# Twelve shared units instead of ten behind the last expert group, with the final additions attached two units sooner

**Profiler page.** How to read it: one execution, slowest core, us unless ns; L and a number is a source line. 1 busy time by engine, 2 the same in 40 slices (tenths; PEclk the granted TensorE clock), 3 DMA queues, 4 the chain that set the end, 5 groups by cost and what they waited for, 6 DMA issues and landing times.

```text
span 341.0 us, 9266 instructions
## 1 busy us (share of the span) xinstructions
PE 321.7 (94%) x3059; PEld 307.2 (90%) x3059; DVE 265.1 (78%) x1072; ACT 206.6 (61%) x450; POOL 253.3 (74%) x257
## 2 busy tenths in 40 slices
PE   7899998899999999999999999999999999799974
PEld 7788787789999999999999899999999989699974
DVE  5789997787878778787979797888878776846595
ACT  4789935446566595757476857565696657464210
POOL 5887767457687778688788877887878887877464
PEclk9999999799999999999999999999999999999998
DMA  6999545499898888788988888888878797933797
GB/s 185 353 384 355 144 104 148 155 266 341 193 226 192 213 175 234 152 238 184 230 183 225 172 213 187 207 218 207 202 187 214 164 246 192 229 32 33 191 353 218
DMA packets 60126, 71.15 MB, mean 209 GB/s; under 512 B 14896, under 2 KB 47920, under 8 KB 60080
## 3 DMA queue, kind: packets, MB, share of 16 engines
q1 hardware_dynamic: 42736, 56.47, 53.3%
q0 software_dynamic: 15360, 13.12, 25.2%
q10 hardware_dynamic: 1984, 0.98, 1.0%
HBM read 54.72 MB, written 15.43 MB: 206 GB/s over the span
## 4 chain that ended last, share of the span: by engine, by line
PE 62%; ACT 9%; DMA 9%; DVE 7%; issue 7%; POOL 3%; SPq 1%; DVEq 0%; ACTq 0%; POOLq 0%
PE bank L1430 23%; PE bank L1440 10%; PE bank L1349 8%; PE bank L1363 4%; DMA acc<-ys,idx_g 4%; PE bank L1449 3%; ACT L589 2%; PE bank L1477 2%; DMA shw<-in_shared_w 2%; DMA ew<-in_expert_w 2%; PE bank L1501 2%; POOL gath L525 2%; ACT L702 2%; POOL acc L544 1%; PE bank L1517 1%
## 5 line engine op out<-in xcount | busy, mean ns | idle before, releaser
L544 POOL DMA_INDIRECT acc<-ys,idx_g x64 | 103.2, 1612 | 28.6 <-issue 14.1
L1430 PE MATMUL bank<-xe,ew 128*128 128x160 f32 x768 | 117.6, 303 | 3.9 <-ACT xe L642 2.5
L1430 PEld LDWEIGHTS bank<-xe,ew 128*128 128x128 f32 x768 | 110.0, 192 | 6.7 <-ACT xe L642 3.1
L525 POOL DMA_INDIRECT gath<-xng,idx_g x80 | 80.7, 1009 | 30.4 <-issue 19.5
L617 ACT ACTIVATE si<-bank 128x480 f32<-128x480 f32 (+1 forms) x96 | 52.0, 542 | 62.7 <-PE bank L1430 36.1
L843 DVE TENSOR_TENSOR ac<-si,bank 128x480 f32<-128x480 f32 x64 | 41.7, 651 | 24.7 <-ACT si L617 23.2
L1440 PE MATMUL bank<-ew,ac 128*128 128x128 f32 x384 | 55.1, 280 | 0.0
L1349 PE MATMUL bank<-xT,shw 128*128 128x128 f32 x384 | 50.3, 278 | 3.2 <-DVE acs L834 2.4
L1349 PEld LDWEIGHTS bank<-xT,shw 128*128 128x128 f32 x384 | 46.6, 192 | 3.9 <-issue 2.5
L1440 PEld LDWEIGHTS bank<-ew,ac 128*128 128x128 f32 x384 | 48.5, 192 | 0.8 <-issue 0.2
L659 ACT ACTIVATE ys<-bank,gath 128x128 f32<-128x128 f32 x64 | 23.4, 366 | 17.1 <-PE bank L1440 14.6
(11 more groups left out here) (169 smaller groups left out, 565.7 us busy)
## 6 DMA issues: line engine op xcount, KB each, us to landing
ew<-in_expert_w SPq DMA_DIRECT2D x64, 384.0 KB, 4.2
ew<-in_expert_w SPq DMA_DIRECT2D x64, 192.0 KB, 3.4
ew<-acc SPq DMA_DIRECT2D x8, 512.0 KB, 7.5
xng<-xn SPq DMA_DIRECT2D x8, 256.0 KB, 5.4
acc<-zeros SPq DMA_DIRECT2D x4, 512.0 KB, 5.5
acc<-betas SPq DMA_DIRECT2D x4, 512.0 KB, 3.7
x_sb<-in_x SPq DMA_DIRECT2D x7, 256.0 KB, 7.0
gath<-xng,idx_g POOLq DMA_INDIRECT x80, 4.1
```

The lines of the kernel that those rows point to most:

```text
L525: pool.indirect_dma_start(out=gath[:, p, m, :], out_offset=None, in_=xng, in_offset=bass.IndirectOffsetOnAxis(ap=idx_g[:, g % 5, m:m + 1], ...
L544: pool.indirect_dma_start(out=acc[adds_to[g, m]], out_offset=bass.IndirectOffsetOnAxis(ap=idx, axis=0), in_=src, in_offset=None, compute_o ...
L1430: last = pe.matmul(h_view(n, half_ + 1, CAP)[:, c, :], ew[p][m][:, k * P:(k + 1) * P], xe[:, p, m, :], start=True, stop=True)
```

**Starting point.**

| what | value |
|---|---|
| median of 3 runs (lowest to highest) | 341.19 us (339.12 to 343.14) |
| the profiled execution's own time; its span | 342.83 us; 341.0 us |
| busy share of the span: PE, DVE, ACT, POOL | 94%, 78%, 61%, 74% |
| stretch 268 to 284 us: PE, DVE, ACT, POOL busy of 16.00; DMA share | 15.43, 11.22, 10.47, 12.96; 0.82 |
| stretch 298 to 312.5: the same, of 14.50 | 14.39, 6.91, 8.12, 11.28; 0.39 |
| stretch 312.5 to 329: the same, of 16.50 | 16.23, 11.29, 4.21, 8.92; 0.76 |
| stretch 329 to 341: the same, of 12.00 | 5.17, 8.31, 0.98, 5.80; 0.76 |
| first expert matmul (L1430) of groups 12, 13, 14, 15 | 250.07, 266.59, 281.19, 297.49 us |
| late units' first matmul (L1349) | 312.65 us |
| last expert-output scatter issued | 316.85 us |

**Computes.**

```python
def _swiglu(x, w1, w2):
    h = x @ w1.T
    x1, x2 = jnp.split(h, 2, axis=-1)
    return x1 * jax.nn.silu(x2) @ w2.T

shared_out = _swiglu(x, shared_w1, shared_w2)
...
h = jnp.einsum('ech,efh->ecf', buf, expert_w1)      # buf: gathered rows of 64 experts
x1, x2 = jnp.split(h, 2, axis=-1)
out = jnp.einsum('ecf,ehf->ech', x1 * jax.nn.silu(x2), expert_w2)
y = jnp.where(valid[:, None], out[se, rank] * sw[:, None], 0.0)
combined = jnp.zeros((T, H), x.dtype).at[st].add(y)
return (shared_out + combined).reshape(B, S, H)
...
x = x + attention(xn) + ffn(xn)                     # xn = layernorm(x)
```

**Modification.** The shared units of groups 11 and 12 are taken out of those groups. Twelve units (tiles 20 to 31) instead of ten (22 to 31) stand behind the last group, and group 15 takes tile 19 instead of 21. The additions of the accumulators follow the late units two tiles sooner in number, the two last ones are spread otherwise between the units, a store of tiles 24 to 27 waits for unit 27, and ScalarE's two last stores change places.

```diff
--- before.py
+++ after.py
@@ -28,16 +28,16 @@
     H, DH = 16, D // 16
     EPS_LN, EPS_ATT, EPS_QK = 1e-5, 1e-3, 1e-6
     LOW = -3.0e38
-    BEHIND = 21
+    BEHIND = 19
     RB = 4
     NR = NT // RB
     HALF = NT // 2
     WARM = 18
-    ROUTED, EARLY, LATE = 4, 8, 10
+    ROUTED, EARLY, LATE = 4, 8, 12
     assert NG == B and M * NT == P and P + REST == CAP
 
-    unit = {g: EARLY + g for g in range(NG - 3)}
-    unit[NG - 1] = EARLY + NG - 3
+    unit = {g: EARLY + g for g in range(NG - 5)}
+    unit[NG - 1] = EARLY + NG - 5
     assert EARLY + len(unit) + LATE == NT
 
     pieces = [(0, 8), (8, 16), (16, 24), (24, 28), (28, 32)]
@@ -396,9 +396,13 @@
             acc_landed(1)
             for h in (2, 3, 0, 1):
                 acc_load(1, h)
-            for r in (4, 6, 0):
-                sp.wait_ge(fin_done, finals.index(r) + 1)
-                sp.dma_start(out_n[:, tiles(r), :], x_sb[:, tiles(r), :]).then_inc(out_sem, 16)
+            sp.wait_ge(fin_done, finals.index(4) + 1)
+            sp.dma_start(out_n[:, tiles(4), :], x_sb[:, tiles(4), :]).then_inc(out_sem, 16)
+            sp.wait_ge(fin_done, finals.index(6) + 1)
+            sp.wait_ge(y_done, down_at['s', 27] + 1)
+            sp.dma_start(out_n[:, tiles(6), :], x_sb[:, tiles(6), :]).then_inc(out_sem, 16)
+            sp.wait_ge(fin_done, finals.index(0) + 1)
+            sp.dma_start(out_n[:, tiles(0), :], x_sb[:, tiles(0), :]).then_inc(out_sem, 16)
             sp.wait_ge(fin_pool, 2)
             sp.dma_start(out_n[:, tiles(3), :], x_sb[:, tiles(3), :]).then_inc(out_sem, 16)
             sp.wait_ge(y_done, down_at['s', NT - 1] + 1)
@@ -798,11 +802,10 @@
             act.dma_start(out_n[:, tiles(5), :], x_sb[:, tiles(5), :]).then_inc(out_sem, 16)
             act.wait_ge(fin_pool, 1)
             act.dma_start(out_n[:, tiles(2), :], x_sb[:, tiles(2), :]).then_inc(out_sem, 16)
-            act.wait_ge(fin_done, finals.index(7) + 1)
+            act.wait_ge(fin_done, finals.index(1) + 1)
+            act.dma_start(out_n[:, tiles(1), :], x_sb[:, tiles(1), :]).then_inc(out_sem, 16)
             act.wait_ge(y_done, down_at['s', NT - 2] + 1)
             act.dma_start(out_n[:, NT - RB:NT - 1, :], x_sb[:, NT - RB:NT - 1, :]).then_inc(out_sem, 16)
-            act.wait_ge(fin_done, finals.index(1) + 1)
-            act.dma_start(out_n[:, tiles(1), :], x_sb[:, tiles(1), :]).then_inc(out_sem, 16)
 
         @block.vector
         def _(dve):
@@ -842,7 +845,7 @@
                     dve.wait_ge(a_full, a_at['rest', g - 2] + 1)
                 dve.tensor_tensor(ac[:, g % 2, m, :, :], si[:, n % 2, :, :], h_view(n, 1, CAP), ALU.mult).then_inc(ac_done, 1)
 
-            first_by, second_by = 26, 29
+            first_by, second_by = 24, 27
 
             def shared_add(s):
 
@@ -853,7 +856,7 @@
                 if s >= first_by:
                     dve.wait_ge(first_done, s // RB - 3)
                 if s >= second_by:
-                    dve.wait_ge(fin_done, finals.index(7) + 1)
+                    dve.wait_ge(fin_done, finals.index(s // RB) + 1)
                 where = X if s >= NT - LATE and s % 2 == 1 else Y
                 dve.tensor_tensor(x_sb[:, s, :], x_sb[:, s, :], where[:, 0:P], ALU.add).then_inc(y_done, 1)
 
@@ -1242,34 +1245,38 @@
                 dve.tensor_tensor(x_sb[:, tiles(r), :], x_sb[:, tiles(r), :], acc_back(1, r), ALU.add).then_inc(fin_done, 1)
 
             finish(NG - 2)
-            for s in range(NT - LATE, 25):
+            for s in range(NT - LATE, 23):
                 shared_mul(s)
-                if s == 24:
+                if s == 22:
                     finish(NG - 1)
                 shared_add(s)
+            shared_mul(23)
+            add_first(4, 22)
+            shared_add(23)
+            shared_mul(24)
+            add_first(5, 23)
+            add_first(6, 23)
+            shared_add(24)
             shared_mul(25)
-            add_first(4, 24)
+            add_first(7, 24)
             shared_add(25)
             shared_mul(26)
-            add_first(5, 25)
-            add_first(6, 25)
+            add_second(4, 25)
+            add_second(5, 25)
             shared_add(26)
             shared_mul(27)
-            add_first(7, 26)
+            add_second(6, 26)
             shared_add(27)
             shared_mul(28)
-            add_second(4, 27)
-            add_second(5, 27)
+            add_second(7, 27)
             shared_add(28)
             shared_mul(29)
-            add_second(6, 28)
-            add_second(7, 28)
+            add_second(0, 28)
             shared_mul(30)
-            add_second(0, 28)
+            shared_add(29)
+            add_second(1, 29)
             shared_mul(31)
-            shared_add(29)
             shared_add(30)
-            add_second(1, 30)
             shared_add(31)
 
         @block.tensor
```

**After the run.** New time over old: 1.0097, so slower.

The changed kernel takes 344.3 us (median of 26 runs, 340.32 to 348.06) against 340.89 us (26 runs, 337.72 to 343.65) for the kernel before: a ratio of 1.0097, 95% interval 1.0072 to 1.0122. That is 3.3 to 3.4 us slower; a single execution of either kernel scatters by about 1%, so only the ratio, taken over the fast runs (those within 1.5% of the fastest of their kernel), carries the verdict. The traced executions took 345.62 us (changed, span 343.8) and 342.83 us (before, span 341.0), 1.3 and 1.9 us above their kernels' medians, so differences between the two traces of a few tenths of a microsecond are not firm.

The account below looks back on a forecast made before the run. The prediction saw TensorE and GpSimd's gather and scatter stream as side-by-side limits in groups 11 to 14. Two more late units cost 4.0 us: 4.0 - 0.5 - 0.8 = +2.7, thus 343.9 us, between 340.8 and 346.8.

Parts of the forecast that it names:

- TensorE runs ahead and then waits: Groups 11 to 14: TensorE loses about 4.0 us of work, then waits in group 14 for group 13's scatter to land.
- GpSimd's full stream: Groups 11 to 14: gathers and scatters run nearly without gaps, 16.0 us from group 11's remainder scatter to group 12's.
- The GpSimd limit: Groups 11 to 14: GpSimd's stream, as full as TensorE and not lightened by the change, sets when group 14's copy can run.
- The groups give back 0.5 us: End of group 14: GpSimd's few longer gaps and a shorter scatter landing return 0.5 us, perhaps 1.5.
- Waits among the last units close up, -0.8 us: Behind the last group: waits among the last units, about 1 us, largely close up, counted as -0.8 us.
- the large stall: Behind the last group: the 2.39 us stall caused by the additions stays, and later units run freely at 2.01 us each.
- the additions kept their place: Behind the last group: additions tied to units two sooner stay put in time; the last, at 337.22 before, comes near 340.
- The last store follows as before: End of the kernel: the last store follows the last addition as it did before, with no time gained or lost.

**Why the time came out near the forecast, and which steps did not hold.**

The forecast was 343.9 us, 2.7 above the 341.19 us known then for the kernel before. Measured were 344.3 us against 340.89, and a ratio of 1.0097 (1.0072 to 1.0122): 3.3 to 3.4 us more.

**The main cause.** In groups 11 and 12 the two shared units ran in time in which TensorE would otherwise have waited; behind the last group nothing hides them. With the two units taken out of the groups and put nowhere the time stayed at a ratio of 1.0010 (0.9971 to 1.0049), so the groups give back nothing that can be measured. With the units moved behind the last group and nothing else changed the ratio was 1.0077 (1.0039 to 1.0115), and with the whole change 1.0097: that is the price of two units at 2.01 us each in the open, less what little comes back.

**"TensorE runs ahead and then waits": held in outcome, not in place.** The forecast said that TensorE would gain 4.0 us in groups 11 and 12 and lose most of them by the end of group 14, to a copy that waits for a landed GpSimd scatter. The trace shows it losing them at once: group 11 went from 15.94 to 15.77 us, group 12 from 16.52 to 17.15, and over groups 11 to 13 TensorE's waits name VectorE's S_s (the attention's state, 1.6 us), VectorE's eq (which remainder rows share a token, 1.4 us, all in groups 11 and 12) and ScalarE's copies (0.8 us). With five remainder scatters left out of GpSimd's stream, about 9.5 us of it, the two groups still took 15.77 and 17.02 us. So GpSimd's full stream, correctly read, was not what stopped TensorE there. The step that failed was to take a unit's 2.01 us as freed without asking what else in that group would end the wait: group 13, which has no unit, takes 14.6 us, but groups 11 and 12 also have a routing table, whose first matmul waited 0.72 us for eq in each, and group 12 begins behind a square root with two table loads (1.28 us each) on ScalarE. And a group without a unit runs in another order: eq stands behind the attention's scaling on VectorE, and TensorE goes to the attention's output at once. The forecast did not count that order. It is a part of what ate the freed time: with TensorE's turning and VectorE's eq put forward again in these two groups, and the attention's residual moved to the group's end, group 11 took 14.40 us instead of 15.77.

**The GpSimd limit is real, as the second in line.** With VectorE's and TensorE's work in the two groups reordered so that the waits for S_s and eq go, group 11 fell to 14.40 us, and the time did not move beyond its interval (1.0086 against 1.0097): groups 13 and 14 grew to 16.28 and 16.64 us, and ScalarE waited 8.1 us for landed scatters where it had waited 0.9. With the reorder and five remainder scatters left out together, groups 11 to 14 took 59.4 us instead of 62.6 and the kernel 339.40 us (0.9949); the kernel before with the same lighter stream took 340.15 us (0.9982). Where both limits are lifted the move costs nothing that these runs can tell. The reorder was not tried on the kernel before, so what it would be worth there is open.

**"The groups give back 0.5 us": under-sized.** In the traces the late units begin 1.35 us sooner (312.65 to 311.30). Of this 0.60 was there already at group 11's first matmul (234.13 against 233.53), which the change does not touch, and 0.74 came over groups 11 to 14: group 12 lost 0.63 and group 14 won 1.31, as one wait of 1.8 us for a slowly landing scatter (6.19 us from its issue) is absent. Group 14 is as short, 14.7 us, in the run with the units left out and in the one with the units moved alone. Whether the kernel before has that wait in most of its executions is open, as it was traced once. Nor is the 1.35 us firm: over the eight traces of this case TensorE entered group 11 between 231.54 and 234.30 us, though no kernel was changed ahead of group 10, and with the units moved and nothing else changed, which leaves the groups as in the changed kernel, the last scatter was issued at 314.44 us against 316.72.

**"Waits among the last units close up, -0.8 us": wrong sign.** The small waits, 0.27 and 0.63 us before, became 0.88, 0.94 and 1.00; with the large stall, TensorE's waits behind the last group grew from 3.3 to 4.8 us. TensorE came 1.35 us sooner to a stretch whose events did not: VectorE finished the last attention tiles behind GpSimd's last rstd (a scale factor that these tiles need; issued at 317.86 before, 317.71 after), and the accumulators' loads began at 318.40 and 318.17, with the first of them landed at 322.37 and 322.84. The waits of 0.88 and 0.94 us stand there, at 321.06 and 324.27 us. The large stall from VectorE's additions stayed as forecast (2.39 before, 1.95 after), and the additions kept their place.

**"The last store follows as before": it followed faster.** From the last addition's end to the span's end it took 341.0 - 337.51 = 3.5 us before and 343.8 - 341.82 = 2.0 after. The last 64 KB store needed 2.7 us to land before and 1.5 after, by the DMA issues of the end (out, queue, KB, us to landing), before and after:

```profile
out<-x_sb SPq DMA_DIRECT2D x1, 64.0 KB, 2.7
```

```profile
out<-x_sb SPq DMA_DIRECT2D x1, 64.0 KB, 1.5
```

The block stores had time to drain, as the additions kept their place while two more units ran behind them. With the units moved and the additions left tied to the old tile numbers neither thing happened: the waits were 3.3 us as before, the last store again needed 2.7 us, and the end came 3.1 us behind the last addition. So both belong to the additions' new places, and in the traces they cancel, 1.5 us each: -1.35 + 4.02 + 1.5 + 0.1 - 1.5 = +2.8 us between the two traced spans. That the forecast's sum came near was in part luck, as two of its terms (0.5 us back from the groups, 0.8 us back from the last units) were off by 0.85 and by 2.3 us in opposite directions and the faster end made up the rest.

**What stays open.** No run separates how much of group 12's length is ScalarE's square root and how much VectorE's chain; the square root was not moved alone. With the reorder and the lighter stream together group 12 still took 15.30 us against 14.40 of group 11, with the square root in place; that the 0.9 us are the square root's is not shown.

**What to carry to other kernels.**

A busy engine's filler work is only worth moving if, in the very stretch that it leaves, nothing else ends at the same time: list what the next instruction would wait for with the filler gone, first inside the stretch and then in the stream beside it. Look too at what else the program does differently where the filler is gone, such as the order of its other work. Here two limits stood one behind the other in the changed kernel: groups 11 to 14 took 62.6 us, lifting either limit alone left them at 62.2 (lighter stream) and 63.8 us (reorder), and both together brought 59.4. The cheap test is to leave the work out altogether: if the time does not fall, its place is free, and any place without cover costs its full length.

**What the runs showed of the hardware.**

Landings of GpSimd's scatters vary with little change in their issue: 6.19 us for one issued at 290.36 us in the kernel before, where the DMA engines are 90% busy (288 to 296.6 us), and 3.43 us for one at 314.66 us in the changed kernel, where they are 43% busy (311.3 to 318.2 us). GpSimd is busy 1.67 and 1.57 us with the two. The Trainium skill, "Perfetto Trace Analysis", section "Summary: the profiler window per engine type", says that the profiler's interval of such an instruction leaves out the data movement; the trace agrees, and a wait on a landed scatter is found only in the waits of whoever needs it.
